# A graph, attention and mixture-of-experts layer on one core: later divisions with the 1e-6 added by TensorE, row statistics in the table stage, and the first table loaded in the weights' stage

## The chip, the cores and the metric

The kernel runs on 1 core of one Trainium2 chip. The metric is the device time of one execution in microseconds. Before the change it is 2176.92 us (median of 3 runs, 2176.53 to 2177.95).

## What is computed

The input is x (3125 nodes by 256 features) and 50000 edges (src, dst). Everything is float32. Cut to what matters:

```
xn = layernorm(x)
# graph part, 3 layers
for l in range(3):
    e   = relu((h[dst] - h[src]) @ theta[l].T + h[src] @ phi[l].T)
    agg = segment_max(e, src)                       # over the edges of each node
    h   = relu((agg - mean) * rsqrt(var + 1e-5) * gamma[l] + beta[l])
# linear attention, 8 heads of 32
q, k, v = feature_map(xn@wq+bq), feature_map(xn@wk+bk), xn@wv+bv
kv, k_sum = sum_l k v^T, sum_l k
mix = (q @ kv) / (q @ k_sum + 1e-6) @ wo + bo
x   = x + h + mix
# 8 experts, the best 2 for each node
x   = x + moe(layernorm(x))
```

Since the term of the source node does not depend on the edge, an edge needs only the row a[dst] = h[dst] @ theta.T, and the kernel takes a maximum over gathered rows of a.

## The kernel before, in words

The 3125 nodes are sorted by their number of edges and lie in 25 tiles of 128. The program is a row of stages with a barrier between them.

**The table stage** builds the table of what each gather has to fetch, in 20 chunks of 20 batches of 125 edges. For each chunk VectorE (DVE) makes 20 one-hots (`ohg`, L873), which TensorE (PE) multiplies by those of ScalarE (`ohq`) into the table's PSUM bank. It then prepares the inputs of a chunk three ahead (`xc`, `lot`, `xw`), waits for PE and picks the place of each edge out of PSUM (`rm`, `gq`, L855 and L862). The last four chunks are written out one by one: the first of them still prepares inputs, the first two pick, the last two only make one-hots. At the end the table (`tab_i`, `tof`) goes to DRAM. In this stage's beginning the rows of x are sorted into `xin`.

**The weights' stage** loads the weights through SyncE's (SP's) queue, thetas and phis first. DVE takes statistics of each row of `xin` (`bn_stats`, L1160), aggregates them, subtracts thetas from phis (L1179, after a wait for their six loads), and PE turns weights and normalized rows, in this order. **The projection stage** computes the rows of a and scatters them to DRAM.

**A layer** gathers. GpSimd (POOL) issues one indirect DMA for each slot of 128 edges into a ring of 8 buffers (`ring`, L1494), whose indices lie in `tab`. DVE takes the maximum of each buffer into `best` (L1557); a *gather step* is 8 of these, and ahead of it DVE's sequencer loads eight offsets from `tiles_of` (L1548). POOL may not issue into a buffer until DVE has used it. The rows of the first 638 nodes are not gathered: PE picks them by one-hot matmuls out of three bf16 parts. This is a *hot tile*: 60 matmuls (L1403) into four PSUM banks, one DVE reduction over them (L1536), five operations that make the one-hots of two hot tiles ahead (`pick`, L1527 and L1529), and one maximum into `best` (`hot_take`, L1544). As there is one set of banks, PE starts a hot tile only when DVE has reduced the one before.

In layers 1 and 2 the attention's queries run in between, in 4 chunks of 400 nodes for each layer. On PE a chunk is: query (L1290), hot tile 2c, sums (L1300 and L1301: numerator and denominator for two groups of heads), hot tile 2c+1, mix (L1308, the product with wo). On DVE the denominator and the numerator are divided, once for each of the two groups (`divide`, L1331 to L1341). What DVE does in which gather step is fixed by the list `after_step`: each entry names what comes ahead of that gather step, and a chunk takes three entries, called A, B and C below.

Of the kernel before, what the change touches and what calls it, by code (L numbers as in the profile page):

```python
# [20 lines left out]
P = 128  # L21
# [37 lines left out]
def build(nc, t, out):  # L59

    ctx = ExitStack()
    with ctx:
# [68 lines left out]
        hot_on = sb("hot_on", [P, 1])  # L131

# [407 lines left out]
        with ExitStack() as c3:  # L540
# [64 lines left out]
            with nc.Block() as block:  # L605
# [187 lines left out]
                def _(dve):  # L793
# [38 lines left out]
                    with dve.Fori(0, windows) as w:  # L832
# [32 lines left out]

                        def step(c, i, fronts, loads):
                            cc = w * NC + c
                            dve.wait_ge(gq_ready, cc + 1)
                            for qd in range(QD):
                                for b in range(4 * qd, 4 * qd + 4):  # L870

                                    dve.wait_ge(hot_used, cc * CB + b + 1 - RG + hot0)
                                    dve.tensor_scalar(ohg[b % RG][:], code[:], gq[i][:, b, 0:1],  # L873
                                                      dv_e[:, bass.ds(c * CB + b, 1)], ALU.is_equal, ALU.mult
                                                      ).then_inc(ohg_ready, 1)
                            if loads:
                                one_hots(c + 3, 1 - i)
                            if fronts:
                                dve.wait_ge(ohq_ready, cc * 2 + 2)
                                pick(cc + 2, c + 2, i)  # L880
# [72 lines left out]
        hot_rows = q_room[:, 0:HU * D].rearrange("p (u d) -> p u d", u=HU)  # L953
        quot_room = sbr("quot_room", [P, 2 * H2 * QC])
# [112 lines left out]
        LOADS3 = 16 * 10  # L1067

        with ExitStack() as c6:
# [8 lines left out]
            stats = sb6("stats", [P, NT, 6])  # L1078
# [3 lines left out]
            with nc.Block() as block:  # L1082
                @block.sync
                def _(sp):
# [18 lines left out]

                    sp.wait_ge(neg_made, 1)
# [46 lines left out]
                def _(dve):  # L1151
# [7 lines left out]
                    for n in range(NT):  # L1159
                        dve.bn_stats(stats[:, n, :], xin[:, n, 0:D])  # L1160
                    dve.memset(kv_bd[:], 0.0)
                    dve.memset(ones_row[:], 1.0).then_inc(dve3, 1)
# [112 lines left out]
        class Queries:  # L1275
# [18 lines left out]
            def sums(self, pe, i, again):  # L1294
# [3 lines left out]
                for g in range(H2):  # L1298
                    for bank, w in ((2 - 2 * g, kv_bd), (3 - 2 * g, ks_bd)):
                        pe.matmul(ps[bank][:, 0:QC], w[:, g, :], q_pos[:, g, :], start=True, stop=False)  # L1300
                        mm = pe.matmul(ps[bank][:, 0:QC], w[:, g, :], q_exp[:, g, :], start=False, stop=True)  # L1301
                    mm.then_inc(self.nd_ready, 1)
# [27 lines left out]
            def divide(self, dve, i, g, again):  # L1330
# [5 lines left out]
                dve.tensor_scalar(den[:, g, :], ps[3 - 2 * g][:, 0:QC], 1e-6, None, ALU.add).then_inc(self.den_set, 1)  # L1336
                dve.wait_ge(self.den_set, 2 * n + 1)
                dve.reciprocal(den[:, g, :], den[:, g, :]).then_inc(self.den_set, 1)
                dve.wait_ge(self.den_set, 2 * n + 2)
# [4 lines left out]
        def after_step(l):  # L1344
# [7 lines left out]
            if l:  # L1352
                for c in range(NQ):
                    plan[at] += [("hot", 2 * c), ("divide", c)]
                    plan[at + 1] += [("hot", 2 * c + 1)]
                    at, n = at + 3, n + 2
# [4 lines left out]
        for l in range(LAYERS):  # L1361
# [28 lines left out]
            with nc.Block() as block:  # L1390
# [66 lines left out]
                def _(sp):  # L1457
# [5 lines left out]
                    if l == 0:  # L1463
                        sp.dma_start(tab[:], table_dram[0]).then_inc(tab_loaded, 16)
                        sp.dma_start(tiles_of[:], tile_dram[0:1]).then_inc(tab_loaded, 16)
                    else:
                        sp.sem_inc(tab_loaded, 32)
# [295 lines left out]
        with ExitStack() as c10:  # L1763
# [3 lines left out]
            stats5 = sb10("stats5", [P, NT, 6])  # L1767
# [41 lines left out]
            with nc.Block() as block:  # L1809
# [122 lines left out]
                def _(dve):  # L1932
# [26 lines left out]
                    def total(g):  # L1959
# [5 lines left out]
                        for k in range(U):  # L1965
                            n = g * U + k
                            dve.wait_ge(y_added, n + 1)
                            ins = dve.bn_stats(stats5[:, n, :], xin[:, n, 0:D])
                        step(ins)
                        for k in range(U):  # L1970
                            n = g * U + k
                            ins = dve.bn_aggr(mv5[:, n, :], stats5[:, n, :])
# [295 lines left out]
```

## Time and profile before

| | |
|---|---|
| median of 3 runs | 2176.92 us |
| the profiled execution, its own time | 2176.08 us |
| its span | 2174.3 us |
| busy: PE, DVE, ACT, POOL | 1537.9, 1379.8, 618.1, 1011.6 us |
| table stage, about | 165 to 463 us |
| weights' stage, projection stage | 470 to 499 us, 499 to 536 us |
| layers 0, 1 and 2 gather | 539 to 873, 945 to 1330, 1404 to 1790 us |

The span runs from the first to the last instruction on the core; the execution's own time is 1.8 us longer, and the median of the runs 0.84 us above that. Times below are in us from the span's start. A row of the timeline gives the start, the duration, the engine, the line, what is written and read, how often, and in brackets how long the engine sat idle ahead of it and which instruction ended that. "issue" there means that nothing which the profile shows was waited for.

### The profile page before, as it was taken

The page shows a single profiled execution, that of the slowest core. Times are in us where ns is not written, and L with a number is a line of the kernel's source. Part 1 is how long each engine was busy: PE and PEld are TensorE (multiplying, and loading weights), DVE is VectorE, ACT ScalarE, POOL GpSimd, SP SyncE. Part 2 cuts the span into 40 slices and gives each one's busy share as a digit, 9 for nine tenths or more (in the row PEclk, how much of TensorE's full clock was granted, in tenths as well). Part 3 has the DMA queues.
Part 4 walks back from the last instruction along what each step waited for, and adds up shares of the span by engine and source line. Part 5 has one row for each costly group of instructions (what it writes and reads, how often), then busy time and mean ns, then how long its engine had stood idle before and what let it go on. Part 6 is the DMA issues. An engine that isn't in the chain of part 4 may idle for free. (4 is left out here: it accounts for less than half of the span.)

```text
span 2174.3 us, 36970 instructions
## 1 busy us (share of the span) xinstructions
PE 1537.9 (71%) x9364; PEld 1123.3 (52%) x9365; DVE 1379.8 (63%) x3333; ACT 618.1 (28%) x1463; POOL 1011.6 (47%) x1038
## 2 busy tenths in 40 slices
PE   4616888846599996656766774567767755739998
PEld 3414555524377775444545563445546644716665
DVE  7874777874467776626675666357666667536665
ACT  1105777743411111552000001551000006602222
POOL 1005000004777777366656664575655672653333
PEclk9856999978799998687988887788879875569999
DMA  2009544312444443133333332242333335324343
GB/s 68 0 0 278 179 143 142 109 55 70 131 122 126 128 126 102 51 110 102 105 93 104 107 104 63 84 126 85 106 95 105 113 97 196 142 79 63 62 62 53
DMA packets 121978, 222.25 MB, mean 102 GB/s; under 512 B 24994, under 2 KB 75849, under 8 KB 121620
## 3 DMA queue, kind: packets, MB, share of 16 engines
q0 software_dynamic: 54144, 133.25, 22.5%
q1 hardware_dynamic: 67588, 87.78, 13.3%
q8 instruction: 31, 0.51, 0.1%
q14 instruction: 71, 0.58, 0.1%
q10 hardware_dynamic: 144, 0.13, 0.0%
HBM read 164.67 MB, written 56.81 MB: 102 GB/s over the span
## 5 line engine op out<-in xcount | busy, mean ns | idle before, releaser
L1494 POOL DMA_INDIRECT ring<-a_rows,tab x744 | 722.5, 971 | 379.4 <-DVE best L1557 180.4
L1403 PE MATMUL bank<-part,pick 128*128 128x256 bf16 x4200 | 536.0, 295 | 156.5 <-DVE hot_max L1536 156.5
L1403 PEld LDWEIGHTS bank<-part,pick 128*128 128x128 bf16 x4200 | 438.9, 106 | 269.8 <-issue 190.0
L1557 DVE TENSOR_TENSOR best<-best,ring 128x256 f32 x768 | 327.5, 426 | 283.9 <-DVE best L1557 115.8
L1011 POOL DMA_INDIRECT a_rows<-a_st,rowid x75 | 72.1, 962 | 375.9 <-DVE a_st L1004 356.7
L1536 DVE TENSOR_REDUCE hot_max<-bank 128x256 f32<-128x2048 f32 x75 | 171.7, 2290 | 116.5 <-PE bank L1403 116.5
L1649 ACT ACTIVATE agg_t<-bank 128x256 f32 (+1 forms) x75 | 27.7, 383 | 475.1 <-PE bank L1638 473.0
L2143 POOL DMA_INDIRECT out<-yo,yid x52 | 81.1, 1560 | 137.7 <-DMA out<-yo,yid 102.2
L873 DVE TENSOR_SCALAR ohg<-code,gq,dv_e 125x512 f16<-125x512 f16 x400 | 132.7, 410 | 2.7 <-PE bank L708 2.7
L748 ACT ACTIVATE far<-iota,gq 125x128 f16<-125x128 f16 x400 | 120.9, 389 | 5.9 <-DVE gq L862 5.8
L708 PE MATMUL bank<-ohg,ohq 125*128 125x512 f16 x400 | 112.2, 389 | 13.8 <-DVE ohg L873 13.8
L1030 PE MATMUL bank<-w_ab,xs 128*128 128x256 f32 x300 | 74.8, 408 | 65.5 <-ACT xs L1621 46.0
L1621 ACT ACTIVATE xs<-agg_t,shift,scale 128x128 f32 (+1 forms) x250 | 101.5, 482 | 46.4 <-PEq L82 41.8
L2161 PE MATMUL bank<-w,xt 128*128 x216 | 106.0, 615 | 1.1 <-DVE xt L2211 1.0
L1030 PEld LDWEIGHTS bank<-w_ab,xs 128*128 128x128 f32 x300 | 60.2, 205 | 80.2 <-ACT xs L1621 34.4
L1638 PE MATMUL bank<-ident,a_st 128*128 128x128 f32 x150 | 33.4, 380 | 94.4 <-DVE a_st L1682 91.1
L2178 PE MATMUL bank<-w,ht 128*128 x416 | 98.4, 379 | 0.0
L739 ACT ACTIVATE eqm<-bank 125x500 f16<-125x500 f32 x100 | 57.4, 574 | 138.7 <-PE bank L668 138.5
L2224 DVE TENSOR_TENSOR hb<-bank,b 128x512 f32<-128x512 f32 x54 | 37.4, 692 | 81.2 <-PE bank L2161 81.2
L1529 DVE TENSOR_SCALAR pick<-wanted,iota_u 128x512 bf16<-128x512 f16 x280 | 87.6, 374 | 0.0
L678 PEld LDWEIGHTS bank<-oh_hi,eqm 125*125 125x125 f16 x400 | 49.6, 137 | 63.4 <-issue 51.0
L995 PE MATMUL bank<-w_ab,xs 128*128 128x256 f32 x300 | 72.1, 399 | 12.0 <-ACT xs L1621 7.7
(410 smaller groups left out, 2393.9 us busy)
## 6 DMA issues: line engine op xcount, KB each, us to landing
xb_dram<-pad_row SPq DMA_DIRECT2D x20, 1300.0 KB, 11.6
wanted<-hot_dram SPq DMA_DIRECT2D x75, 256.0 KB, 3.4
lo_bc<-lo_dram SPq DMA_DIRECT2D x20, 625.0 KB, 4.9
ring<-a_rows,tab POOLq DMA_INDIRECT x744, 2.8
w<-in_L_ffn_W SPq DMA_DIRECT2D x16, 512.0 KB
row<-xb_dram SPq DMA_DIRECT2D x56, 130.0 KB, 2.1
xin<-x_perm POOLq DMA_DIRECT2D x1, 3212.5 KB, 16.6
xin<-in_x SPq DMA_DIRECT2D x1, 3072.0 KB
```

The lines of the kernel that those rows point to most:

```text
L708: pe.matmul(ps[7][:, 0:WIN], ohq[i][:, b, :], ohg[b % RG][:], start=False, stop=False, skip_group_check=True).then_inc(hot_used, 1)
L748: ins = act.activation(far[hb][:, b - b0, :], iota[0:EB, 0:P], ACT.Abs, bias=gq[i][:, b, 1:2], scale=-1.0)
L873: dve.tensor_scalar(ohg[b % RG][:], code[:], gq[i][:, b, 0:1], dv_e[:, bass.ds(c * CB + b, 1)], ALU.is_equal, ALU.mult).then_inc(ohg_ready, 1)
L1030: mm = pe.matmul(ps[k][:, 0:D], xs[k][:, h, :], w_ab[:, self.l, h, D:2 * D], start=h == 0, stop=h == 1)
L1403: mm = pe.matmul(banks[:, c0:c0 + D], pick1[p][:, u, k % KH * P:(k % KH + 1) * P], parts[i][:, u, :], start=u == blocks[0] and i == 0, sto ...
L1494: pool.indirect_dma_start(ring[s % K][:], None, a_rows[l], bass.IndirectOffsetOnAxis(ap=tab[:, s:s + 1].bitcast(U32), axis=0)).then_inc(la ...
L1529: ins = dve.tensor_scalar(to[:, u, :], wanted[b][:, KH * P:KP * P], iota_u[:, u - 1:u], None, ALU.is_equal)
L1536: dve.tensor_reduce(hot_max[:], banks[:, b * KP * D:(b + 1) * KP * D] .rearrange("p (k f) -> p f k", f=D), AX_X, ALU.max).then_inc(hot_bes ...
L1557: dve.tensor_tensor(m, m, ring[k][:], ALU.max).then_inc(used, 1)
L1621: ins = nc.scalar.activation(xs[k][:, h, :], agg_t[:, h, bass.ds(n * P, P)], ACT.Relu, bias=shift[:, h:h + 1], scale=scale[:, h:h + 1])
L2161: mm = pe.matmul(ps[2 + k][:], xt[k][:, h, :], w1[:, bass.ds(e, 1), h, :].rearrange("p a o -> p (a o)"), start=h == 0, stop=h == 1)
L2178: mm = pe.matmul(ps[6 + k][:, 0:D], ht[k][:, h, :], w2[:, bass.ds(e, 1), h, :].rearrange("p a o -> p (a o)"), start=h == 0, stop=h == HC - 1)
```

## The change

Four things are changed. In `sums`, PE adds 1e-6 to the denominator: one more matmul for each group of heads, a row of 1e-6 (`least`) times a single 1.0 that is broadcast over 400 columns. DVE's addition of 1e-6 is removed, and the reciprocal reads PSUM. `divide` moves from the first to the second of the three plan entries of a chunk, ahead of that entry's hot tile. The 25 `bn_stats` over the rows move into the last four chunks of the table stage (7, 7, 7 and 4). The first load of the table is issued in the weights' stage instead of at the beginning of layer 0. The statistics' buffer is shared by two stages and lives throughout.

```diff
@@ table stage, DVE @@
+                        def row_stats(part):
+                            if part == 0:
+                                dve.wait_ge(x_loaded, 16)
+                            for n in range(part * 7, min(part * 7 + 7, NT)):
+                                dve.bn_stats(stats[:, n, :], xin[:, n, 0:D])
...
                             if loads:
                                 one_hots(c + 3, 1 - i)
+                            if isinstance(c, int):
+                                row_stats(c - (NC - 4))
                             if fronts:
                                 dve.wait_ge(ohq_ready, cc * 2 + 2)
                                 pick(cc + 2, c + 2, i)
@@ weights' stage, SP @@
+                    sp.dma_start(tab[:], table_dram[0]).then_inc(loaded3, 16)
+                    sp.dma_start(tiles_of[:], tile_dram[0:1]).then_inc(loaded3, 16)
                     sp.wait_ge(neg_made, 1)
@@ weights' stage, DVE @@
-                    for n in range(NT):
-                        dve.bn_stats(stats[:, n, :], xin[:, n, 0:D])
                     dve.memset(kv_bd[:], 0.0)
+                    dve.memset(least[:, 0:P], 1e-6)
+                    dve.memset(least[:, P:P + 1], 1.0)
@@ sums, PE @@
-                        mm = pe.matmul(ps[bank][:, 0:QC], w[:, g, :], q_exp[:, g, :], start=False, stop=True)
+                        mm = pe.matmul(ps[bank][:, 0:QC], w[:, g, :], q_exp[:, g, :], start=False, stop=w is kv_bd)
+                    mm = pe.matmul(ps[3 - 2 * g][:, 0:QC], least[:, 0:P], least[:, P:P + 1].broadcast_to([1, QC]), start=False, stop=True)
@@ divide, DVE @@
-                dve.tensor_scalar(den[:, g, :], ps[3 - 2 * g][:, 0:QC], 1e-6, None, ALU.add).then_inc(self.den_set, 1)
-                dve.wait_ge(self.den_set, 2 * n + 1)
-                dve.reciprocal(den[:, g, :], den[:, g, :]).then_inc(self.den_set, 1)
-                dve.wait_ge(self.den_set, 2 * n + 2)
+                dve.reciprocal(den[:, g, :], ps[3 - 2 * g][:, 0:QC]).then_inc(self.den_set, 1)
+                dve.wait_ge(self.den_set, n + 1)
@@ after_step @@
-                    plan[at] += [("hot", 2 * c), ("divide", c)]
-                    plan[at + 1] += [("hot", 2 * c + 1)]
+                    plan[at] += [("hot", 2 * c)]
+                    plan[at + 1] += [("divide", c), ("hot", 2 * c + 1)]
@@ layer 0, SP @@
-                    if l == 0:
-                        sp.dma_start(tab[:], table_dram[0]).then_inc(tab_loaded, 16)
-                        sp.dma_start(tiles_of[:], tile_dram[0:1]).then_inc(tab_loaded, 16)
-                    else:
-                        sp.sem_inc(tab_loaded, 32)
+                    sp.sem_inc(tab_loaded, 32)
```

On DVE, a chunk of layers 1 and 2 begins in the program before like this (`quot_room` holds `den` and `quot`, `bank` is PSUM, an ISA row is a sequencer instruction such as a wait):

```order
L1536 TENSOR_REDUCE hot_max<-bank 128x256
L1527 TENSOR_SCALAR pick_1<-wanted_1,iota_p 128x512
L1529 TENSOR_SCALAR pick_1<-wanted_1,iota_u 128x512 x4
L1336 TENSOR_SCALAR quot_room<-bank 128x400
L1338 RECIPROCAL quot_room<-quot_room 128x400
L1340 TENSOR_TENSOR quot_room<-bank,quot_room 128x400
...
L1548 TENSOR_LOAD tiles_of
L1548 ISA x16
L1544 TENSOR_TENSOR best<-best,hot_max 128x256
```

Here the offsets of the gather step are loaded behind the divisions. In the changed program the same place, and where the divisions now stand, eight `L1564` maxima later:

```order
L1543 TENSOR_REDUCE hot_max<-bank 128x256
L1534 TENSOR_SCALAR pick_1<-wanted_1,iota_p 128x512
L1536 TENSOR_SCALAR pick_1<-wanted_1,iota_u 128x512 x4
L1555 TENSOR_LOAD tiles_of
L1555 ISA x16
L1551 TENSOR_TENSOR best<-best,hot_max 128x256
...
L1349 RECIPROCAL quot_room<-bank 128x400
L1351 TENSOR_TENSOR quot_room<-bank,quot_room 128x400
...
L1543 TENSOR_REDUCE hot_max<-bank 128x256
```

The divisions moved behind the first gather step of the chunk and ahead of the second hot tile's reduction; no offsets are loaded right behind them any more.

On PE, the sums of one chunk with what stands behind them, in the changed program:

```order
L1312 MATMUL bank<-q_room,ks_bd 128x400
L1313 MATMUL bank<-q_room,ks_bd 128x400
L1314 MATMUL bank<-least 128x400
...
L1414 MATMUL bank<-part_1,pick_1 128x256 x60
L1321 MATMUL bank<-quot_room,w_o 128x400 x4
```

The order on PE is the same as before but for the `least` matmul, which stands once behind each group's four.

On DVE, the end of the table stage's chunk 16, and of the place between chunks 18 and 19, in the changed program:

```order
L848 TENSOR_SCALAR xw<-xc 128x20x25
L872 BN_STATS stats<-xin 128x6 x7
L889 ISA
L853 REGISTER_ALU
L856 TENSOR_TENSOR rm<-bank,oh_hi 125x500 x2
```

The statistics stand ahead of the wait (L889) for the picks of the chunk; in chunks 18 and 19 no pick follows them.

## Rows read from the trace of the kernel before

**Rows 1.** Timeline of DVE, layer 1, one chunk: start, duration, instruction, idle ahead

```profile
1045.03 0.56 DVE L1336 TENSOR_SCALAR quot_room<-bank 128x400 f32<-128x400 f32 x1
...
1054.96 0.43 DVE L1544 TENSOR_TENSOR best<-best,hot_max 128x256 f32<-128x256 f32 x1 [2.30 <-issue]
1055.53 0.43 DVE L1557 TENSOR_TENSOR best<-best,ring 128x256 f32 x1
...
1060.25 2.28 DVE L1536 TENSOR_REDUCE hot_max<-bank 128x256 f32<-128x2048 f32 x1
...
1064.56 0.42 DVE L1557 TENSOR_TENSOR best<-best,ring 128x256 f32 x1
...
1072.40 0.42 DVE L1557 TENSOR_TENSOR best<-best,ring 128x256 f32 x1 [2.98 <-issue]
...
1078.04 0.43 DVE L1557 TENSOR_TENSOR best<-best,ring 128x256 f32 x1 [0.77 <-DMA ring<-a_rows,tab]
1078.38 2.29 DVE L1536 TENSOR_REDUCE hot_max<-bank 128x256 f32<-128x2048 f32 x1
```

**Rows 2.** Line L1548 between 1022 and 1028 us: duration ns, first and last start

```profile
L1548 DVEq TENSOR_LOAD <-tiles_of x1: 598/598/598, 1023.0 to 1023.0; - x1
```

**Rows 3.** Timeline of POOL, layer 1, the same chunk

```profile
1056.22 1.18 POOL L1494 DMA_INDIRECT ring<-a_rows,tab  x1 [7.01 <-DVE best L1557]
...
1075.21 0.95 POOL L1494 DMA_INDIRECT ring<-a_rows,tab  x1 [0.30 <-issue]
```

**Rows 4.** Timeline of DVE, layer 1: first hot tile, and the first behind the chunks

```profile
1004.17 2.29 DVE L1536 TENSOR_REDUCE hot_max<-bank 128x256 f32<-128x2048 f32 x1 [3.55 <-PE bank L1403]
...
1152.43 2.28 DVE L1536 TENSOR_REDUCE hot_max<-bank 128x256 f32<-128x2048 f32 x1
```

**Rows 5.** Line L1336: durations ns min/median/max, first and last start

```profile
L1336 DVE TENSOR_SCALAR quot_room<-bank x16: 555/563/565, 1007.8 to 1580.3; 128x400 f32<-128x400 f32 x16
```

**Rows 6.** Timeline of PE, layer 1, the same and the next chunk

```profile
1052.72 2.95 PE L1308 MATMUL bank<-quot_room,w_o 128*128 128x400 f32 x8 [0.48 <-DVE quot_room L1340]
...
1062.68 9.57 PE L1403 MATMUL bank<-part,pick 128*128 128x256 bf16 x60 [4.32 <-DVE hot_max L1536]
...
1080.81 6.71 PE L1403 MATMUL bank<-part,pick 128*128 128x256 bf16 x60 [3.18 <-DVE hot_max L1536]
```

**Rows 7.** Timeline of POOL, layer 1, while DVE splits the hot rows

```profile
979.24 1.79 POOL L1494 DMA_INDIRECT ring<-a_rows,tab  x1 [0.30 <-issue]
```

**Rows 8.** Timeline of DVE, the last four chunks of the table stage

```profile
431.45 1.26 DVE L855 TENSOR_TENSOR rm<-bank,oh_hi 125x500 f32<-125x500 f32 x2 [2.32 <-PE bank L678]
...
444.75 1.26 DVE L855 TENSOR_TENSOR rm<-bank,oh_hi 125x500 f32<-125x500 f32 x2 [4.28 <-PE bank L678]
...
447.22 13.01 DVE L873 TENSOR_SCALAR ohg<-code,gq,dv_e 125x512 f16<-125x512 f16 x40
460.93 0.43 DVE L890 TENSOR_SCALAR tab_h<-bank 128x100 f32<-128x100 f32 x2 [0.70 <-PE bank L722]
```

**Rows 9.** Timeline of DVE, the weights' stage

```profile
470.49 8.25 DVE L1160 BATCH_NORM_STATS2 stats<-xin 128x6 f32<-128x256 f32 x25
...
482.20 1.70 DVE L1179 TENSOR_TENSOR ph<-ph,th 128x1536 f32<-128x1536 f32 x1
```

**Rows 10.** Timeline of SP's queue in the weights' stage: the last load of phis

```profile
472.37 0.47 SPq L1087 DMA_DIRECT2D ph<-in_L_gnn_phis  x1
```

**Rows 11.** Line L1087, all three loads: time from issue to landing

```profile
DMA to landing us min/median/max: 3.0/4.0/4.7
```

**Rows 12.** Timeline of POOL: first gather of layer 0, and of layer 1

```profile
542.74 0.99 POOL L1494 DMA_INDIRECT ring<-a_rows,tab  x1 [9.27 <-DMA tiles_of<-tile_dram]
...
946.30 0.97 POOL L1494 DMA_INDIRECT ring<-a_rows,tab  x1 [8.57 <-DVE iota_u L1566]
```

**Rows 13.** Timeline of DVE: its first instruction in layer 0, and in layer 1

```profile
539.71 0.16 DVE L1560 MEMSET first_step<- 1x127 int32 x1 [10.34 <-PEq L82]
...
945.40 0.16 DVE L1560 MEMSET first_step<- 1x127 int32 x1 [11.76 <-PEq L82]
```

More of the change, by code:

```diff
@@ L131, in build @@
         hot_on = sb("hot_on", [P, 1])
+        stats = sb("stats", [P, NT, 6])
         c2 = ExitStack()
@@ L953, in build @@
         hot_rows = q_room[:, 0:HU * D].rearrange("p (u d) -> p u d", u=HU)
+        least = sbr("least", [1, P + 1])
         quot_room = sbr("quot_room", [P, 2 * H2 * QC])
@@ L1066, in build @@
         var_ready, std_ready = sem("var_ready"), sem("std_ready")
-        LOADS3 = 16 * 10
+        LOADS3 = 16 * 12
         with ExitStack() as c6:
@@ L1077, in build @@
             id_g = sb6("id_g", [P, NT])
-            stats = sb6("stats", [P, NT, 6])
             mv = sb6("mv", [P, NT, 2])
@@ L1766, in build @@
             xb = sb10("xb", [P, NT, XROW])
-            stats5 = sb10("stats5", [P, NT, 6])
             mv5 = sb10("mv5", [P, NT, 2])
@@ L1967, in total @@
                             dve.wait_ge(y_added, n + 1)
-                            ins = dve.bn_stats(stats5[:, n, :], xin[:, n, 0:D])
+                            ins = dve.bn_stats(stats[:, n, :], xin[:, n, 0:D])
                         step(ins)
@@ L1971, in total @@
                             n = g * U + k
-                            ins = dve.bn_aggr(mv5[:, n, :], stats5[:, n, :])
+                            ins = dve.bn_aggr(mv5[:, n, :], stats[:, n, :])
                         step(ins)
```

## The prediction

> **What bounds the kernel now.** I read the page first: PE is busy 71% of the span and DVE 63%, so no engine is the bound throughout, and each stage has to be read by itself. Its chain of waits covers only the expert stage at the end, which the change leaves as it is. So I took the timelines of the four places that the change touches.
>
> In layers 1 and 2 the chunks run at DVE's pace. Every reduction of a hot tile but the first follows the last gather at once, with no wait for PE [rows 1, 4]; PE waits 3 to 4 us for DVE ahead of its hot tiles [rows 6]. POOL, which fills the ring, stops for 7.01 us while DVE divides [rows 3]. The four chunks of layer 1 take from 1004.17 to 1152.43, 148.26 us or 37.07 each [rows 4].
>
> Inside a chunk DVE idles 2.30 us behind the divisions, put down to "issue" [rows 1]. That is the load of the eight offsets: where no division precedes it, it starts at 1023.0, together with a hot tile's reduction, and is over before the one-hots are [rows 2], and from the reduction to the first gather nothing is lost: 1060.25 to 1064.56, 4.31 us [rows 1]. Behind a division the sequencer first waits for the last reciprocal, so the load has no cover.
>
> At the end of the table stage DVE sets the pace with 40 one-hots in a row, and then waits 0.70 us for PE; in the two chunks ahead it waits 2.32 and 4.28 us [rows 8]. In the weights' stage thetas and phis are subtracted at 482.20, behind 8.25 us of row statistics [rows 9], though the last load was issued at 472.37 [rows 10]. Layer 0 begins with POOL waiting for the table: its first gather starts 3.03 us after DVE's first instruction, in layer 1, which loads no table first, 0.90 us [rows 12, 13].
>
> **The divisions, in layers 1 and 2.** Removed are two additions in each of 8 chunks, 16 by 0.56 us [rows 5]. Moved is the pair of divisions, from A to B. I rebuild a chunk from rows 1. The stretch from the first addition to `hot_take`, 1045.03 to 1054.96, is 9.93; without the 2.30 of idle and the two additions (1.12) two divisions are 6.51. In B a hot tile's reduction follows them, which covers the load of the offsets, so the 2.30 go. From a reduction to the first gather it is 4.31; eight gathers and the step to the next reduction are 4.72 (1055.53 to 1060.25), the eighth starting 0.34 before its end, at 4.38. From the first gather of B to the first of C it is 7.84, and this contains C's own idle for its offsets (2.98), which stays. DVE alone would need 4.31 + 4.72 for A, 6.51 + 4.31 + 7.84 up to C, and 4.72: 32.41.
>
> What is late next is POOL. It stops with a full ring while DVE divides, and starts again 0.69 after B's first gather (1055.53 to 1056.22); the fifteenth issue after that one is 18.99 later, and DVE takes it 2.83 after its issue (1075.21 to 1078.04) [rows 1, 3]. Counted from B's first gather, C's eighth buffer is there at 0.69 + 7 x 1.27 + 2.83 = 12.4 (DVE wants it at 12.2), and the next A's eighth at 0.69 + 18.99 + 2.83 = 22.51 (DVE wants it at 12.4 + 0.34 + 4.31 + 4.38 = 21.4). Then come 0.34, the divisions and the next hot tile: 22.51 + 0.34 + 6.51 + 4.31 = 33.67 for a chunk. In the first chunk the ring is full, and it takes 4.31 + 4.72 + 6.51 + 4.31 + 12.4 + 0.34 = 32.6. Four chunks: 32.6 + 3 x 33.67 = 133.6 against 148.26, 14.7 less. Layer 2 runs the same program (half of the 16 additions are its own), so 29.4 in all.
>
> Behind the chunks the hot tiles alternate between PE and DVE, and that stretch only moves forward. Bounds: DVE alone (32.41 each) would give 18.6 for a layer, 37 in all. The other end is that the load of the offsets or a POOL wait comes back elsewhere and only the additions go, 9; and if the reciprocal pays for reading PSUM all that the addition took, nothing of that 9 is left either. I take no extra for that read: two divisions keep 6.51 for two reciprocals and two multiplications, over ten times an addition that itself reads PSUM, so arithmetic sets it and not the read.
>
> PE gets two `least` matmuls in each chunk. The mix's four matmuls of the same 400 columns in float32 stand as 8 records in 2.95 [rows 6], so one is 0.74 at most, 1.5 for a chunk. Moved behind B's divisions is the mix, and with it the next query. Counted from A's reduction, the divisions end at 1.1 (POOL) + 4.31 + 4.72 + 6.51 = 16.6. Mix and query are 2 x 2.95 and a slow hot tile 9.57 [rows 6]: 32.1, and DVE asks for it at 33.67. The sums (16 records at the same 0.37, 5.9, and 1.5) end 5.8 into the next chunk, a slow hot tile 15.4, and DVE asks at 16.6. Both are covered, by 1.6 and 1.2; that is thin, and uncovered they cost what they exceed.
>
> **The row statistics.** 8.25 us for 25 is 0.33 each [rows 9]. Seven are 2.31: in chunk 16 the wait of 2.32 hides them, in chunk 17 that of 4.28. Between chunks 18 and 19 nothing hides them, 2.3. Behind chunk 19 four take 1.3 against a wait of 0.70, 0.6 more [rows 8]. Together +2.9; bounds 2.3 and 8.25, all of it.
>
> **The weights' stage.** Without them the subtraction waits for the last load: 472.37 + 4.7 (the longest landing) = 477.1 instead of 482.20, a gain of 5.1 [rows 9 to 11]. The table's two loads stand in SP's queue behind those of weights and biases and ahead of three small stores, so they delay nothing that is wanted early, and more than 10 us of turning weights and rows hide them. The two new memsets lie under the load wait; without that cover they would cost some 0.3. Bounds: 0, if the loads land later, and 8.0, if they land before DVE is ready.
>
> **Layer 0.** 3.03 - 0.90 = 2.1 less [rows 12, 13]; SP's hot-row loads come earlier too. Bounds 0 (the first gather then waits for something else) and 3.
>
> **The sum.** -29.4 - 5.1 - 2.1 + 2.9 = -33.7, from the profiled execution's own 2176.08: 2142.4. The median of the runs is 0.84 higher, so 2143.
>
> **Rivals.** (1) *POOL becomes the bound.* POOL needs 8 x 3 x 1.27 = 30.4 for a chunk and has only 3.2 of slack left; where its issues stretch, DVE waits. For it speaks that one took 1.79 instead of 0.95 beside a DVE operation that reads two SBUF inputs [rows 7]. Against it, 15 issues beside one-hots and gathers average 1.27. If the stretches or a returning load eat the 2.30, the chunk gains only 1.2 to 2: 8 x 1.5 = 12, with the other terms 16, so 2161.
>
> The Trainium skill (SBUF — State Buffer, "Who interferes with whom") says that GpSimd and some VectorE instructions exclude each other from a shared port pair for a whole instruction. Rows 7 agree. By the same rule a reciprocal with one SBUF or PSUM input outside the two-port modes leaves POOL alone, and the sum would not change; if it did lock POOL, this rival's time would follow.
>
> (2) *No wait for POOL appears.* 37 instead of 29.4: 2135.
>
> (3) *PE ends up late, and the kernel is slower.* Mix, query and hot tile follow the divisions in a row, at 16.6. PE idles from the end of its hot tile until then, and after an idle of 4.32 us the same 60 matmuls took 9.57 instead of 6.71 [rows 6], the mark of the lower of its two clock levels, 1.2 GHz, for a part of them. At that level throughout, mix and query take twice 5.9, 11.8, and the hot tile 13.4, so the chunk becomes 16.6 + 25.2 = 41.8, 4.7 over 37.07. Over 8 chunks that is +38; less the other terms' 4.3, 2211. The kernel is slower from the point where the three together exceed 37.07 - 16.6 + 0.5 = 21; at full level they are 12.6, and with the slow tile 15.5. The trace has no such case.
>
> The Trainium skill (TensorE: Matmul & The Clock Gate, "HAM oscillation — how this bites in real kernels") warns of exactly such a loop, where each wait drops the clock and the next piece starts slow. The rows agree in part: one of two hot tiles is slow. By the rule at its worst rival 3's time would come.
>
> (4) *The change doesn't show*: each gain is taken back by the next wait, as in stages bound by another engine; 2177. Against it, three waits are named by the trace itself.
>
> **How the numbers follow.** The forecast 0.72, its own range 2136 to 2150; rival 1 0.14; rival 2 0.07; rival 3 0.04; no change 0.03. Faster by over 0.2% (4.4 us, what a measurement can tell here) 0.93, within 0.2% 0.03, slower 0.04. The range for 8 in 10 takes in rival 2's time and a part of rival 1: 2134 to 2158.
>
> **What would show it.** Right: a reduction every 33 to 34 us pair by pair in the chunks, no "issue" idle of 2.3 ahead of `hot_take`, POOL's stop down from 7 to about 3.6, `mix` starting right after the second division and a short DMA wait ahead of A's last gather; the subtraction at about 7 us after the stage begins instead of 12; POOL's first gather of layer 0 0.9 after DVE's first instruction; 40 one-hots with a gap of 2.3. Wrong: DVE waiting for PE at a chunk's reductions, POOL's issues longer than 0.95 beside the divisions, or the phis landing late.

## The result, and the profile after

| | before | after |
|---|---|---|
| median of 8 runs, us | 2177.0 | 2140.21 (2137.58 to 2141.79) |
| ratio, with 95% interval | | 0.9831 (0.982 to 0.9841) |
| profiled execution, own time / span, us | 2176.08 / 2174.3 | 2144.55 / 2142.8 |
| chunks of layer 1 / layer 2, us | 148.26 / 147.98 | 132.64 / 134.12 |

The kernel is 36.8 us faster; 2143 with 2134 to 2158 was forecast. The profiled execution of after is 4.3 above the median of its runs (its ten executions lie between 2135.42 and 2144.55), which has to be kept in mind where its trace is set against the sum.

The ring's gathers and the hot tiles in the page's part 5 (groups of instructions by line, with busy time, mean ns, idle time ahead and what ended it), changed kernel:

```profile
L1501 POOL DMA_INDIRECT ring<-a_rows,tab x744 | 724.7, 974 | 344.9 <-issue 177.5
L1414 PE MATMUL bank<-part,pick 128*128 128x256 bf16 x4200 | 507.5, 285 | 89.7 <-DVE hot_max L1543 89.7
```

Ahead of the hot tiles PE waits 89.7 us for `hot_max`, where it waited 156.5 before.

Timeline of DVE, changed kernel, layer 1, one chunk; it answers to [rows 1]:

```profile
1035.42 2.28 DVE L1543 TENSOR_REDUCE hot_max<-bank 128x256 f32<-128x2048 f32 x1
...
1039.16 0.41 DVE L1551 TENSOR_TENSOR best<-best,hot_max 128x256 f32<-128x256 f32 x1
...
1044.86 0.42 DVE L1564 TENSOR_TENSOR best<-best,ring 128x256 f32 x1 [0.56 <-DMA ring<-a_rows,tab]
1045.20 2.65 DVE L1349 RECIPROCAL quot_room<-bank 128x400 f32<-128x400 f32 x1
...
1051.55 2.28 DVE L1543 TENSOR_REDUCE hot_max<-bank 128x256 f32<-128x2048 f32 x1
...
1055.62 0.43 DVE L1564 TENSOR_TENSOR best<-best,ring 128x256 f32 x1
...
1063.40 0.42 DVE L1564 TENSOR_TENSOR best<-best,ring 128x256 f32 x1 [2.97 <-issue]
...
1068.51 2.29 DVE L1543 TENSOR_REDUCE hot_max<-bank 128x256 f32<-128x2048 f32 x1
...
1078.29 0.42 DVE L1564 TENSOR_TENSOR best<-best,ring 128x256 f32 x1 [0.63 <-DMA ring<-a_rows,tab]
...
1084.99 2.28 DVE L1543 TENSOR_REDUCE hot_max<-bank 128x256 f32<-128x2048 f32 x1
```

No idle time stands ahead of `hot_take` (L1551) any more. The reciprocal takes 2.65 from PSUM as it did from SBUF, and the two divisions are 6.35 (1045.20 to 1051.55). From one second-entry reduction to the next it is 33.44. From B's first gather to the next A's eighth it is 22.67 (1055.62 to 1078.29).

Timelines of POOL and of PE, changed kernel, the same chunk; they answer to [rows 3, 6]:

```profile
1056.31 1.19 POOL L1501 DMA_INDIRECT ring<-a_rows,tab  x1 [3.40 <-DVE best L1564]
```

```profile
1051.69 5.70 PE L1321 MATMUL bank<-quot_room,w_o 128*128 128x400 f32 x8 [7.13 <-DVE quot_room L1351]
1057.18 2.91 PE L1302 MATMUL bank<-f_t,w_q 128*128 x8
1059.93 6.71 PE L1414 MATMUL bank<-part,pick 128*128 128x256 bf16 x60
...
1069.26 0.94 PE L1314 MATMUL bank<-least 1*128 1x400 f32 x2
```

POOL's stop is 3.40 instead of 7.01. PE idles 7.13 ahead of the mix, whose eight records then take 5.70 instead of 2.95, and the hot tile behind them is at full pace again. Busy time of each engine while the mix runs (the number behind POOL's is the clock that PE was granted, as a share of full speed):

```profile
1051.70:1057.10 5.40, 5.40 (x8) 2.85 (x9) 4.86 (x10) 0.59 (x1) 1.74 (x2) 0.50 0.30 79
```

The granted clock is 0.50 there, the lower of the two levels (1.2 of 2.4 GHz).

Timeline of DVE, changed kernel, table and weights' stage [rows 8, 9], and layer 0 [rows 13]:

```profile
431.25 2.38 DVE L872 BATCH_NORM_STATS2 stats<-xin 128x6 f32<-128x256 f32 x7
433.66 1.26 DVE L856 TENSOR_TENSOR rm<-bank,oh_hi 125x500 f32<-125x500 f32 x2
...
446.96 1.26 DVE L856 TENSOR_TENSOR rm<-bank,oh_hi 125x500 f32<-125x500 f32 x2 [1.99 <-PE bank L679]
...
455.89 2.38 DVE L872 BATCH_NORM_STATS2 stats<-xin 128x6 f32<-128x256 f32 x7
...
464.63 1.42 DVE L872 BATCH_NORM_STATS2 stats<-xin 128x6 f32<-128x256 f32 x4
465.94 0.43 DVE L900 TENSOR_SCALAR tab_h<-bank 128x100 f32<-128x100 f32 x2
...
482.70 1.76 DVE L1191 TENSOR_TENSOR ph<-ph,th 128x1536 f32<-128x1536 f32 x1 [3.68 <-DMA ph<-in_L_gnn_phis]
...
539.63 0.16 DVE L1567 MEMSET first_step<- 1x127 int32 x1 [10.33 <-PEq L82]
```

The subtraction now waits for the load of phis. POOL's first gather of layer 0, changed kernel [rows 12]:

```profile
540.55 1.00 POOL L1501 DMA_INDIRECT ring<-a_rows,tab  x1 [7.17 <-DVE iota_u L1573]
```

It starts 0.92 after DVE's first instruction there, instead of 3.03.

### The profile page after: what moved, and what is told of

The parts are those of the page before. It is cut to its first block and busy times, and to the rows that moved or that the text cites. A ratio compares the mean times of both kernels' runs of the same rounds, so it can differ in the third digit from the quotient of the medians.

```text
span 2142.8 us, 37021 instructions
## 1 busy us (share of the span) xinstructions
PE 1542.1 (72%) x9396; PEld 1123.9 (52%) x9397; DVE 1371.3 (64%) x3319; ACT 618.4 (29%) x1463; POOL 1014.4 (47%) x1038
## 5 line engine op out<-in xcount | busy, mean ns | idle before, releaser
L1414 PE MATMUL bank<-part,pick 128*128 128x256 bf16 x4200 | 507.5, 285 | 89.7 <-DVE hot_max L1543 89.7
L1414 PEld LDWEIGHTS bank<-part,pick 128*128 128x128 bf16 x4200 | 425.0, 102 | 188.1 <-issue 121.5
L1564 DVE TENSOR_TENSOR best<-best,ring 128x256 f32 x768 | 327.7, 427 | 284.1 <-DVE best L1564 115.0
L1041 PEld LDWEIGHTS bank<-w_ab,xs 128*128 128x128 f32 x300 | 60.7, 207 | 80.9 <-ACT xs L1628 34.8
```

The lines of the kernel that those rows point to most:

```text
L1041: mm = pe.matmul(ps[k][:, 0:D], xs[k][:, h, :], w_ab[:, self.l, h, D:2 * D], start=h == 0, stop=h == 1)
L1414: mm = pe.matmul(banks[:, c0:c0 + D], pick1[p][:, u, k % KH * P:(k % KH + 1) * P], parts[i][:, u, :], start=u == blocks[0] and i == 0, sto ...
L1564: dve.tensor_tensor(m, m, ring[k][:], ALU.max).then_inc(used, 1)
```

## The experiments

All medians are set against runs of the kernel before on the same chip (2176.6 to 2177.4 in the three series). The changed kernel wasn't run again in these series, so its 2140.21 and the medians of different series are compared across series; the kernel before differs by 0.8 between them. The chunk columns are from the traces, from the first to the ninth reduction of a hot tile in layers 1 and 2.

| run | median us | ratio to before (95%) | chunks, layer 1 / 2 |
|---|---|---|---|
| a_move | 2156.23 | 0.9905 (0.9891 to 0.992) | 137.20 / 138.66 |
| b_pe_adds | 2167.53 | 0.9957 (0.9945 to 0.997) | 144.09 / 143.62 |
| c_load_under | 2160.55 | 0.9922 (0.991 to 0.9935) | 139.72 / 139.24 |
| d_stats | 2171.02 | 0.9977 (0.9965 to 0.9988) | 148.34 / 148.60 |
| e_table | 2170.64 | 0.9975 (0.9963 to 0.9986) | 148.32 / 147.73 |
| f_c_load_under | 2141.15 | 0.9837 (0.9823 to 0.985) | 132.55 / 133.98 |
| g_split | 2134.43 | 0.9812 (0.9799 to 0.9826) | 128.71 / 129.93 |
| h_least6 | 2209.12 | 1.0153 (1.0139 to 1.0168) | 167.34 / 167.57 |
| k_wide7 | 2168.29 | 0.995 (0.9936 to 0.9964) | 146.00 / 146.27 |
| h_least2 | 2150.04 | 0.9871 (0.9856 to 0.9887) | 135.36 / 137.35 |
| i_no_stats | 2142.84 | 0.9844 (0.983 to 0.9857) | 132.56 / 133.39 |
| j_split_stats | 2131.47 | 0.9791 (0.9778 to 0.9805) | 128.95 / 129.55 |

**The move alone** (a_move, on the kernel before):

```diff
-                    plan[at] += [("hot", 2 * c), ("divide", c)]
-                    plan[at + 1] += [("hot", 2 * c + 1)]
+                    plan[at] += [("hot", 2 * c)]
+                    plan[at + 1] += [("divide", c), ("hot", 2 * c + 1)]
```

> The kernel before, with one edit: the pair of divisions moves from the first to the second of a chunk's three plan entries, ahead of that entry's hot tile. DVE still adds 1e-6. Theory (the load of the eight offsets behind the divisions had no cover, and now gets one): the 2.30 us gap ahead of hot_take goes, and POOL sets the chunk: 22.51 + 0.34 + 7.63 (two divisions with their two additions) + 4.31 = 34.8 us instead of 37.1, over eight chunks with their cheaper first ones some 20 us less, about 2157. Rival (the gap comes back at another gather step, or the place does nothing and the whole gain belongs to PE's addition): the chunk stays at 37.1, 2177.

Measured 20.4 less, as the theory said. The later chunks of layer 1 take 34.2 to 34.7; 34.8 was computed.

**PE's addition alone** (b_pe_adds: `sums`, `divide` and `least` as in the change, the plan as before).

> The kernel before, with one edit: PE adds the 1e-6 and DVE's two additions per chunk are gone; the divisions stay in the first plan entry. Theory: the additions stood on DVE's path, so 1.12 us goes from each of eight chunks, 9.0 in all, and the 2.30 gap ahead of hot_take stays: 2168. Rival 1 (POOL, not DVE, sets the chunk where the divisions are): 0, 2177. Rival 2 (the reciprocal pays for reading PSUM what the addition took): 0 as well, and then the reciprocal takes 3.2 instead of 2.65.

Measured 9.1 less. Line L1340 of this kernel, all 16 reciprocals (durations in ns, min/median/max, first and last start):

```profile
L1340 DVE RECIPROCAL quot_room<-bank x16: 2639/2647/2658, 1007.4 to 1572.5; 128x400 f32<-128x400 f32 x16
```

The reciprocals of the kernel before:

```profile
L1338 DVE RECIPROCAL quot_room<-quot_room x16: 2653/2653/2654, 1008.4 to 1580.9; 128x400 f32<-128x400 f32 x16
```

There they read `den` in SBUF and took 2653 at the median. The read of PSUM costs nothing here. The two parts add up, 20.4 + 9.1 = 29.5, what was forecast for the divisions together.

**The load under the reciprocal, nothing moved** (c_load_under, on the kernel before):

```diff
                 dve.reciprocal(den[:, g, :], den[:, g, :]).then_inc(self.den_set, 1)
+                if under is not None:
+                    under()
                 dve.wait_ge(self.den_set, 2 * n + 2)
```

`under` is the load of the eight offsets of the same plan entry, for group 0.

> The kernel before, with the divisions and additions where they were; only the load of the eight offsets for the same plan entry is written behind the start of the first reciprocal, ahead of the wait for it, so that the sequencer does it while the reciprocal (2.65 us) runs. Theory (the gap is nothing but the uncovered load): the 2.30 goes with the divisions in the old place, 8 times 2.3 is 18.4, unless POOL cuts some of it; 2158 to 2162. Rival (the gain of the move comes from where the divisions stand towards the ring, not from the load): at most 3 us less, 2174 to 2177.

Measured 16.1 less, with every arithmetic instruction where it was. Timeline of DVE and line L1550 (the load) of this kernel:

```profile
1045.39 2.65 DVE L1338 RECIPROCAL quot_room<-quot_room 128x400 f32<-128x400 f32 x1
1048.27 0.58 DVE L1342 TENSOR_TENSOR quot_room<-bank,quot_room 128x400 f32<-128x400 f32 x1 [0.22 <-DVE quot_room L1338]
...
1052.54 0.42 DVE L1546 TENSOR_TENSOR best<-best,hot_max 128x256 f32<-128x256 f32 x1
```

```profile
L1550 DVEq FUSED_REGOPS  x8: 183/183/190, 1046.0 to 1048.0; - x8
...
L1550 DVEq TENSOR_LOAD <-tiles_of x1: 603/603/603, 1045.4 to 1045.4; - x1
```

The sequencer works 2.8 us, from 1045.4 to 1048.2, so the load is longer than the reciprocal by the 0.22 that the multiplication waits; the 2.30 ahead of `hot_take` are gone. That the uncovered load was the gap is thereby shown and not only argued: 8 x (2.30 - 0.22) = 16.6. The Trainium skill (DMA: Bandwidth & Descriptors, "Latency and other measured facts") gives a floor of about 600 ns for a `tensor_load`; the trace agrees with 603. Most of the sequencer's 2.8 us here is not that load but the eight register steps behind it.

**The third entry's load as well** (f_c_load_under, on the changed kernel: C's offsets are loaded under B's first reciprocal).

> The changed kernel, with one edit: the eight offsets of the third plan entry of a chunk are loaded behind the start of the second entry's first reciprocal, so that the third entry has no gap of its own for them (2.6 to 3.0 us in each chunk). Theory (from the second entry's first gather to the next chunk's eighth, POOL's issues set the pace, 22.5 us): DVE only waits longer later, 0 to -2 us, 2138 to 2140. Rival (DVE still sets the chunk and POOL has slack): eight times 2.7 is 21 less, 2119.

Measured 2141.15 against 2140.21: nothing. Timeline of DVE of this kernel, where C's gathers begin (L1566) up to the next reduction:

```profile
1095.98 0.42 DVE L1566 TENSOR_TENSOR best<-best,ring 128x256 f32 x1 [0.20 <-DVE best L1566]
...
1099.13 0.43 DVE L1566 TENSOR_TENSOR best<-best,ring 128x256 f32 x1 [0.77 <-DMA ring<-a_rows,tab]
1100.42 0.43 DVE L1566 TENSOR_TENSOR best<-best,ring 128x256 f32 x1 [0.86 <-DMA ring<-a_rows,tab]
...
1103.21 2.28 DVE L1545 TENSOR_REDUCE hot_max<-bank 128x256 f32<-128x2048 f32 x1
```

C's idle of 2.97 is gone, and waits for the ring of 0.8 us each stand in its place; POOL's stop stays at 3.32. So behind B the ring sets the pace, as the sum had it. DVE has 2.7 us in each chunk that it can't use.

**The split division** (g_split, on the changed kernel):

```diff
-                    plan[at] += [("hot", 2 * c)]
-                    plan[at + 1] += [("divide", c), ("hot", 2 * c + 1)]
+                    plan[at] += [("hot", 2 * c), ("divide", (c, 0))]
+                    plan[at + 1] += [("divide", (c, 1)), ("hot", 2 * c + 1)]
```

> The changed kernel, with the division split: head group 0 is divided in the first plan entry and group 1 in the second, 3.2 us each, and the offsets of each following gather step are loaded behind the start of the reciprocal there, so that no step has a gap for them. Theory (POOL sets the chunk in the changed kernel because both divisions stand on one place of the ring): POOL's stops get shorter, and a chunk takes what POOL's 24 issues need, 24 x 1.27 = 30.4, or a little more, instead of 33.3: eight times 2.4 is 19 less, about 2121. Rival (PE is next: the mix with its hot tile starts when the second group is divided, and has to be done at the third entry's reduction; and group 0's sums are asked for 13 us earlier than before): DVE waits for PE at one reduction in each chunk, and 0 to 10 us are left, 2130 to 2140.

Measured 5.8 less than the changed kernel, with intervals that overlap by a little, and 8.1 less in the chunks by the traces, where 19 was forecast. A later chunk of layer 1 takes 32.0 to 32.2, of layer 2 32.4 to 32.6. Timeline of POOL of this kernel:

```profile
1080.85 0.94 POOL L1503 DMA_INDIRECT ring<-a_rows,tab  x1 [2.06 <-DVE best L1566]
```

Once in each chunk POOL still meets a full ring for 2.06 us, or 2.33 in two chunks of layer 2. 24 issues at 1.255 (a start every 1.25 to 1.26) are 30.1, with the stop 32.2. The forecast had looked at the pauses one by one. From A's reduction (1060.81) to B's first gather it is 19.3 us, time for fifteen issues. POOL makes fourteen in it, and then stands until B's first gather frees a buffer, as DVE takes only A's eight in that stretch; half a division moved within it leaves it as long. The rival's range (2130 to 2140) holds the time, but not its mechanism: between 1002 and 1135 no reduction waits for PE.

**PE loaded with one-row matmuls** (h_least6, on the changed kernel):

```diff
-                    mm = pe.matmul(ps[3 - 2 * g][:, 0:QC], least[:, 0:P], ..., start=False, stop=True)
+                    for again in range(7):
+                        mm = pe.matmul(ps[3 - 2 * g][:, 0:QC], least[:, 0:P], ..., start=False, stop=again == 6)
```

> The changed kernel, with six more of the matmuls that add 1e-6 for each group of heads (the denominator gets 7e-6 instead of 1e-6): twelve more in a chunk, each 0.7 us at most by the prediction's row, 8 to 9 us of PE per chunk in front of the hot tile that follows the sums. Theory (PE has 4 to 7 us of room at that hot tile in the traced run of the changed kernel): the room is used up and 2 to 4 us per chunk come on top, 2154 to 2170, with DVE waiting for PE at the second entry's reduction. Rival 1 (PE is far from the path): 2140, no change. Rival 2 (the room was 1.2, as the prediction said): 7 us per chunk, 2196.

Measured 2209, 69 more than the changed kernel and more than any of the three gave. Timeline of PE of this kernel, layer 1:

```profile
1086.61 0.83 PE L1313 MATMUL bank<-q_room,ks_bd 128*128 128x400 f32 x2
1087.38 5.50 PE L1315 MATMUL bank<-least 1*128 1x400 f32 x14
1092.81 1.70 PE L1312 MATMUL bank<-q_room,kv_bd 128*128 128x400 f32 x2
1094.30 1.54 PE L1313 MATMUL bank<-q_room,kv_bd 128*128 128x400 f32 x2
...
1104.74 8.68 PE L1415 MATMUL bank<-part,pick 128*128 128x256 bf16 x60
```

The seven one-row matmuls take 0.79 each. Behind them the next matmuls of 128 rows take 1.54 to 1.70 instead of 0.83, the hot tile 8.68 instead of 6.72, and no idle time stands between them. The chunks of the two layers are 68 us longer than in the changed kernel, which is nearly the whole loss.

**PE loaded with 128-row matmuls instead** (k_wide7, on the changed kernel):

```diff
+                        for again in range(0 if w is kv_bd else 7):
+                            pe.matmul(ps[bank][:, 0:QC], w[:, g, :], q_pos[:, g, :], start=True, stop=True)
                         pe.matmul(ps[bank][:, 0:QC], w[:, g, :], q_pos[:, g, :], start=True, stop=False)
```

> The changed kernel, with PE loaded in the same place as in the run with six more narrow matmuls, but by matmuls of 128 rows: each group's first matmul of its denominator is done eight times instead of once (each overwrites the last, the result is unchanged), fourteen more in a chunk at 0.67 us each in the changed kernel's trace, 9.4 us. Theory A (in the run with narrow ones the time came in large part from PE's clock, which fell to its lower level while PE worked without a pause on one-row matmuls): here the clock stays at its higher level, PE's chain from the divisions to the second entry's reduction is 26.2 + 9.4 = 35.6 against a period of 33.4, 2 to 3 us for each of eight chunks, 2156 to 2166. Theory B (the matmuls' own time alone made it slow, whatever their shape): as slow as that run, 2200 to 2210.

Measured 2168.3, 41 less than h_least6 for nearly the same time of added matmuls (9.4 and 9.5 us in a chunk). Busy time of each engine, first h_least6 in a long stretch and right behind seven one-row matmuls, then k_wide7 in the same long stretch:

```profile
1040.00:1075.00 35.00, 35.00 (x134) 20.34 (x132) 19.39 (x28) 0.59 (x1) 19.37 (x21) 0.76 0.31 89
1092.80:1098.40 5.60, 5.60 (x9) 2.52 (x8) 3.23 (x10) 0.00 (x0) 4.31 (x5) 0.50 0.60 141
```

```profile
1040.00:1075.00 35.00, 35.00 (x185) 23.26 (x184) 24.03 (x42) 4.19 (x8) 23.20 (x24) 1.00 0.37 106
```

PE works without a pause in all three; with one-row matmuls its clock is 0.76 over the long stretch and 0.50 right behind them, with wide ones 1.00. The clock is theory A's, and the later chunks of layer 1 are 34.9 to 35.3 where 35.6 was computed. The total is 2 above its range, by the first chunk: there the ring is full, DVE comes for its second hot tile after 15.4, and with the longer sums the pair of reductions is 23.4 apart, 7.9 and 7.8 more in the two layers.

**Two more one-row matmuls for each group** (h_least2, the same edit with `range(3)`).

> The changed kernel, with two more of the matmuls that add 1e-6 for each group (the denominator gets 3e-6): four more in a chunk at 0.79 us, as they took in the run with six more, 3.2 us. Theory (PE idles 4.5 to 7.1 us ahead of the mix, so it has that much room): 2140, no change beyond 3 us. Rival (the narrow matmuls bring the clock down as in the run with six more, and what follows takes up to 4.9 us longer): 8 against 4.5 to 7.1, 1 to 3 us for each of eight chunks, 2148 to 2164.

Measured 2150.0, 9.8 more. The rival holds in its range and in its clock, but not in its place. Timeline of PE and of DVE of this kernel, first chunk of layer 1, and PE's busy time and granted clock in the same hot tile:

```profile
1015.10 8.39 PE L1415 MATMUL bank<-part,pick 128*128 128x256 bf16 x60
```

```profile
1023.53 2.29 DVE L1544 TENSOR_REDUCE hot_max<-bank 128x256 f32<-128x2048 f32 x1 [2.96 <-PE bank L1415]
```

```profile
1015.10:1023.40 8.30, 8.30 (x62) 6.82 (x62) 5.41 (x4) 0.00 (x0) 3.79 (x4) 0.79 0.29 79
```

Behind the sums the hot tile takes 8.35 to 8.39 in all eight chunks, instead of 6.71, again without idle time ahead of it: 3.2 us of added matmuls and 1.7 of slower hot tile. The later chunks have room for that (33.0 to 33.5 in layer 1, as in the changed kernel). The first has not: in the changed kernel's trace its hot tile ends at 1016.6 and DVE asks at 1018.2. So DVE waits there, 2.96 in layer 1 and 4.53 in layer 2, where the second group's sums are slow too, and the first pair of reductions is 18.3 and 20.0 apart instead of 15.4 and 15.6, 7.3 in all. The rest of the 9.8 is open.

**Statistics and table, each alone** (d_stats and e_table, on the kernel before), **and the change without the statistics** (i_no_stats).

> The kernel before, with one edit: the 25 row statistics move from the weights' stage into the last four chunks of the table stage. Theory from the traces of both kernels: the end of the table stage comes 2.8 us later and the subtraction of thetas and phis 4.3 earlier, net -1.5: 2175.5. Rival 1 (the 5.0 by which tab_h came later in the traced run belong to the statistics): +0.7, 2177.7. Rival 2 (the loads land as early as forecast, 477.1): -2.2, 2174.8.

> The kernel before, with one edit: the first load of the table is issued in the weights' stage. Theory: POOL's first gather of layer 0 comes 2.1 us earlier and what follows it too, 2174.9 where the kernel before has 2177.0. Rival 1 (the first hot tile of layer 0 is set by the clock that PE happens to have there: with the same 60 matmuls at 6.7 instead of 8.0 to 9.6 us the time moves by up to 3 us either way, whatever the load does): between -4 and +1. Rival 2 (keys and values are asked for by something else): the first gather is 2.1 earlier, the first reduction is not, 0.

> The changed kernel without the moved row statistics: they stay in the weights' stage, the other three edits are there. Theory 1 (by the two traces the statistics cost 2.8 in the table stage and bring 4.3): 1.5 slower than the changed kernel, 2141.7. Theory 2 (the 5.6 by which the kernel before was faster with the statistics moved alone are their worth): 2145.8. Theory 3 (part of the 5.6 and of the 6.8 that the early table brought alone is one thing, PE's clock at layer 0's first hot tile, and can be had once): 2139 to 2142.

d_stats came out 5.6 lower and e_table 6.8 lower, more than any of their mechanisms gives. The four parts add up to 41.9, the whole change to 36.8. In e_table's trace POOL's first gather is 2.1 earlier, as expected, and the first reduction of layer 0 is 4.35 earlier, both counted from DVE's first instruction there. Timeline of PE, first hot tile of layer 0, in the kernel before, the changed kernel and e_table:

```profile
594.77 8.05 PE L1403 MATMUL bank<-part,pick 128*128 128x256 bf16 x60
```

```profile
592.79 8.51 PE L1414 MATMUL bank<-part,pick 128*128 128x256 bf16 x60
```

```profile
592.73 6.72 PE L1405 MATMUL bank<-part,pick 128*128 128x256 bf16 x60
```

DVE's first reduction waits for this tile. Over the traces of all kernels it takes 6.72 (d_stats, e_table, g_split, i_no_stats, j_split_stats) to 9.64, and PE had idled 17 to 21 us ahead of the keys and values just before it. The Trainium skill (TensorE: Matmul & The Clock Gate, "What's actually happening") says that the moment at which the clock rises differs from run to run; the tile's durations in these traces agree. The tile makes 1.3 of d_stats's and of e_table's gain in the traced executions, and the keys and values ahead of it another 0.6 and 1.0 (5.1 and 4.7 us instead of 5.7; the granted clock from 585 to 595 is 0.75 and 0.67 instead of 0.50). So PE's clock gave about 2 us in each of these two traces, which neither edit was meant to change; whether it would in every execution isn't shown, and the rest of the surplus stays open. i_no_stats says what the statistics are worth beside the other three edits: 2142.84 - 2140.21 = 2.6, with intervals that overlap; the traces say 1.5. Theory 1 (2141.7) and the upper end of theory 3 (2142) are the nearest. Theory 2 (2145.8) lies at the edge of the interval and above all five executions (2141.66 to 2143.45), so it is the least likely.

**Split division, statistics where DVE waits** (j_split_stats, on g_split):

```diff
-                            for n in range(part * 7, min(part * 7 + 7, NT)):
+                            for n in range((0, 7, 19, 19, NT)[part], (0, 7, 19, 19, NT)[part + 1]):
```

> The kernel with the split division (2134.4), with the 25 row statistics laid where DVE waits: seven in the table stage's chunk 16 (a wait of 2.32), twelve in chunk 17 (4.28), none between 18 and 19, six behind 19 (0.70), instead of 7, 7, 7 and 4. Theory: nothing hides the seven between 18 and 19 in the changed kernel, 2.38; two more behind 19 cost 0.7; in all 1.7 less, 2132.7. Rival (the end of that stage is set by PE, which then is what DVE waits for): 0, 2134.4.

Measured 3.0 less than g_split, in another series and with intervals that overlap, so the time alone doesn't show it. Timeline of DVE of this kernel, end of the table stage:

```profile
440.48 4.01 DVE L872 BATCH_NORM_STATS2 stats<-xin 128x6 f32<-128x256 f32 x12
444.85 1.26 DVE L856 TENSOR_TENSOR rm<-bank,oh_hi 125x500 f32<-125x500 f32 x2 [0.36 <-PE bank L679]
...
462.19 0.43 DVE L900 TENSOR_SCALAR tab_h<-bank 128x100 f32<-128x100 f32 x2
```

From chunk 16's `rm` to `tab_h` it is 30.64 (431.55 to 462.19), against 32.28 in the changed kernel (433.66 to 465.94): 1.64 less, 1.7 was computed. Its median, 2131.47, is the lowest of all.

## Why the prediction was right, point by point

**The divisions.** Forecast 29.4, measured 15.6 and 13.9 in the two traces, 29.5, and 20.4 + 9.1 in the medians of the two parts. The chunk model holds in its pieces: 22.51 from B's first gather to A's eighth was 22.67; the divisions 6.51 were 6.35; later chunks 33.67, 33.1 to 33.4 in layer 1. POOL's stop was put at about 3.6 and is 3.1 to 3.4 in the later chunks of layer 1. The bound of 18.6 for a layer (DVE alone) wasn't reached, and f_c_load_under shows that POOL is why. One chunk of layer 2 takes 34.6: there A's sixth gather was issued at 1483.46 and taken at 1488.94, 5.5 later instead of 2.8, and a_move's and f_c_load_under's traces have the wait in the same chunk, 1.86 and 2.27. Why that one transfer is slow stays open.

**The PE cover.** This step missed in its size and in one place. It said that both are covered, by 1.6 and 1.2, with slow hot tiles (9.57). For the later chunks that was too little: all hot tiles run at 6.71, and PE idles 4.5 to 8.6 ahead of the mix. What came instead is a slow mix, 4.37 to 5.70 for 2.95. Mix, query and hot tile together were put at 15.5 and take 15.0 in the chunk shown (1051.69 to 1066.64): the slow mix and the fast hot tile cancel, and that was luck. For the first chunk the step had nothing: there 1.5 is the room, and h_least2 and k_wide7 run out of it at once. A `least` matmul was bounded by 0.74 and moves the next instruction by 0.86 to 0.96; that too is covered in the later chunks.

**The row statistics.** Forecast +2.9. From chunk 16's `rm` to `tab_h` it is 29.48 before (431.45 to 460.93) and 32.28 after, +2.80. `tab_h` itself is 5.0 later; the other 2.2 are there before the first changed instruction, in the table stage's first chunks, and no edit touches them.

**The weights' stage.** Forecast -5.1. In the traced execution it is -4.3, as the last of the phis landed 5.3 after its issue instead of 4.7, and was issued 0.2 later in the stage. In the seven other traces with the moved statistics (d_stats, f to h, j, k) the subtraction comes 7.1 to 7.7 behind `neg_row`, against 12.21 before, so -4.5 to -5.1. The wait is the one that was named.

**Layer 0.** Forecast -2.1, and POOL's first gather is 2.11 earlier. The first reduction is only 1.45 earlier in the traced execution, since the hot tile took 8.51 instead of 8.05. The term is right for the gathers and is mixed with PE's clock at the place where DVE reads it.

**The sum.** -29.4 - 5.1 - 2.1 + 2.9 = -33.7 against -36.8 of the medians and -31.5 of the two traced executions. The 5.3 us between these two are not explained by any edit: 4.3 of them is the profiled execution of after, the slowest of its ten. The medians give 3.1 more than the sum; which term that belongs to is open, as the single edits add up to 41.9.

**The rivals.** Rival 1 is there in its mechanism (POOL paces the stretch behind B), which the forecast had already counted, and no issue was stretched by the divisions: of those beside them in layers 1 and 2 all but one take 0.94 or 0.95 (one takes 1.09). Rival 2 would need DVE alone to set the pace; f_c_load_under rules it out. Rival 3's clock drop does occur (0.50 during the mix shown above), but for the mix alone. h_least6 shows a slower kernel of that kind, where sums and hot tile are slow too, with 9.5 us of added matmuls in each chunk besides. Rival 4 is ruled out by the interval.

## What to carry to other kernels

A sequencer that loads registers behind a wait for its own engine's result has nothing to hide them under: write the load between the start of a long instruction and the wait for it. When one pause is removed from an engine that feeds on a ring, count the producer's issues over the whole period before hoping for the second pause; here the first was worth 16 us (c_load_under) and the next nothing (f_c_load_under). Give the first round of a loop its own sum, since its ring is full and its cover is not that of the later rounds.

## What the runs showed of the hardware that was not expected

PE's clock fell while PE was working. In h_least6 the granted clock is 0.50, the lower of the two levels (1.2 and 2.4 GHz), in 5.6 us without idle time right behind 5.5 us of matmuls with one row, and 0.76 over a longer stretch without idle time; with 128-row matmuls in their place it is 1.00. In h_least2 the hot tile slows to 8.39 (clock 0.79) behind 2.3 us of them at a time. The Trainium skill (TensorE: Matmul & The Clock Gate, "HAM oscillation — how this bites in real kernels") ties the drop to waits between bursts of matmuls; the idle of 7.13 ahead of the mix agrees, and h_least6 shows a drop without a wait, where the measurement decides. Whether it is the single row or the data (1e-6 times 1 throughout) that tells these matmuls from the wide ones, these runs can't say. A one-row matmul of 400 columns in float32 is not cheaper than one of 128 rows either: at a granted clock of 1.00 three in a row take 2.22 us, 0.74 each (h_least2), against 0.67.
